# Shared expert of a MoE block, one core: the down projection of a chunk of tokens laid between the gate-up steps of the next chunk

## What was changed

The hardware loops over the chunks are replaced by lists written out, on all engines. In numbers:

- PE: `shared_gate_up(c, m)` for six steps as before; after each step of chunk c, four of the 24 down units of chunk c - 1 (`UNITS`, tile after tile: n = 0, 1, 2, 3). Chunk 0 has no down units between; those of chunk 7 follow at the end. The transposes read the attention output in place.
- Two sets of `hTs`, `xT` and gathered rows `ys`, used in turn. The two `sgs` buffers now lie in `xstage` and `off_diag`, tensors of earlier stages.
- POOL: tokens of chunks 0 and 1 are split ahead of the stage; then per chunk gathers, residual adds, split of chunk c + 2. The copies of attention output and row numbers are gone.
- DVE: tiles 0 and 1 of chunk c - 1 are weighed behind steps 3 and 4 of chunk c (two instructions each), tiles 2 and 3 behind step 5, then one sum of 128x1024 with the residual in place of four of 128x256. `CS`, the steps of `comb_step` per chunk, goes from 12 to 9.
- SP: load of the residual of c + 1 and store of c both once chunk c is complete, as before; there is still one `resid` and one `fin`.

```diff
-        hTs_r = halves("hTs", (JC + 1) * 512, JC + 1, 512)
-        aos = part(CT * KD, CT)
-        ysidx = sb("ysidx", [P, CT, 2], u32)
+        ys = [part(CT * 2 * D, CT, 2) for _ in range(2)]
+        hTs_r = [halves(f"hTs{i}", (JC + 1) * 512, JC + 1, 512) for i in range(2)]
+        xT_r.append(halves("xT1", DC * 512, DC, 512))
...
+        CS = 2 * CT + 1
+        SM = JC + 1
+        UNITS = [(n, m) for n in range(CT) for m in range(SM)]
...
+            for c in range(NCH):
+                if c + 1 < NCH:
+                    load_resid(c + 1)
+                sp.wait_ge(comb_step, START + (c + 1) * CS)
+                sp.dma_start(out_t[:, c * CT:(c + 1) * CT, :], fin).then_inc(out_stored, 16)
...
+            def split_tokens(c):
+                if c >= 2:
+                    pool.wait_ge(sgu_done, START + (c - 1) * SM)
+                high, low = xT_r[c % 2]
...
+            def gather_outputs(c):
...
+                if c >= 2:
+                    pool.wait_ge(comb_step, START + (c - 1) * CS)
...
+            split_tokens(0)
+            split_tokens(1)
+            for c in range(NCH):
+                gather_outputs(c)
+                add_residual(c)
+                if c + 2 < NCH:
+                    split_tokens(c + 2)
...
+            def shared_gate_up(c, m):
+                if m == 0:
+                    pe.wait_ge(xT_split, c * 2 + 2)
+                if m >= 2 and m < JC:
+                    pe.wait_ge(smul_done, c * SM + (m - 1))
+                elif c and m == JC:
+                    pe.wait_ge(smul_done, c * SM)
+                elif c:
+                    pe.wait_ge(smul_done, c * SM - (1 + m))
...
+            def shared_down(c, units):
+                for n, m in units:
+                    if n == 0:
+                        pe.wait_ge(slow_done, c * SM + (m + 1))
+                    if n == 0 and m == JC:
+                        pe.wait_ge(aoT_low, START + c + 1)
+                    if c and m == 0 and n % 2 == 0:
+                        pe.wait_ge(comb_step, START + (c - 1) * CS + (2 * n + 3))
...
+            for c in range(NCH):
+                for m in range(SM):
+                    if m == JC:
+                        transpose_heads(c)
+                    shared_gate_up(c, m)
+                    if c:
+                        shared_down(c - 1, UNITS[CT * m:CT * (m + 1)])
+            shared_down(NCH - 1, UNITS)
...
+            OUTPUT_AT = {3: 0, 4: 1}
...
+                    if c and m in OUTPUT_AT:
+                        for k in range(2):
+                            weigh_output(c - 1, OUTPUT_AT[m], k)
                 low(JC)
...
+                if c:
+                    for n in range(2, CT):
+                        for k in range(2):
+                            weigh_output(c - 1, n, k)
+                    add_resid(c - 1)
+            for n in range(CT):
+                for k in range(2):
+                    weigh_output(NCH - 1, n, k)
+            add_resid(NCH - 1)
```

158 lines of the change are left out of this document (64 added, 94 removed).

## The program it belongs to

```
x_flat = xn.reshape(b * s, d)                      # 4096 x 256
gu = einsum('td,dm->tm', x_flat, shared_w_up_gate) # 256 -> 2 * 704
gate, up = split(gu, [704])
shared = einsum('tm,md->td', silu(gate) * up, shared_w_down)
...
y[tok] += w * out_buf[e_flat, pos]                 # two expert rows per token
out = einsum('bsk,dk->bsd', ao, Wout) + bout       # ao: 64 numbers per token
result = x + (xn + out) + (y + shared)
```

## Where the time went without the edit

| | |
|---|---|
| median of 3 runs | 1806.66 us (1804.5 to 1807.19) |
| profiled execution, its own time | 1801.61 us |
| its span | 1799.9 us |
| of it the shared stage, first gate-up matmul to end | 1563.0 to 1799.9 |
| busy over the span | PE 92%, DVE 84%, ACT 81%, POOL 62% |
| mean granted TensorE clock | 0.977 |

### One profiled run, no edit

The page is one execution under the profiler, slowest core; times in us unless marked ns, Lnnn a source line. Parts: engine busy times, 40 slices in busy tenths (PEclk is TensorE's granted clock), DMA queues, the critical chain, the costliest instruction groups (busy, mean ns, idle before and its releaser), DMA issues.

```text
span 1799.9 us, 33525 instructions
## 1 busy us (share of the span) xinstructions
PE 1658.4 (92%) x9092; PEld 739.2 (41%) x9092; DVE 1514.7 (84%) x4279; ACT 1457.7 (81%) x2723; POOL 1121.8 (62%) x1045
## 2 busy tenths in 40 slices
PE   6989999999999999999999999999976878899897
PEld 5732222222222222222222222222246877877776
DVE  5876789999999999999999999999967675555555
ACT  4689999999999999999999999999965555423131
POOL 2203467777777777777777777776655501666564
PEclk9999999999999999999999999999988998999998
DMA  4511111121211212122111211111154533212131
GB/s 135 202 51 59 40 40 52 56 57 49 56 49 57 57 50 57 48 58 57 49 57 48 58 53 53 52 47 41 44 167 130 150 100 118 85 55 91 49 93 58
DMA packets 74726, 127.22 MB, mean 71 GB/s; under 512 B 21824, under 2 KB 43200, under 8 KB 74688
## 3 DMA queue, kind: packets, MB, share of 16 engines
q0 software_dynamic: 31744, 69.27, 14.0%
q1 hardware_dynamic: 42944, 57.53, 9.8%
HBM read 86.85 MB, written 35.65 MB: 68 GB/s over the span
## 4 chain that ended last, share of the span: by engine, by line
ACT 52%; issue 14%; PE 13%; DVE 10%; POOL 3%; DMA 1%; ACTq 1%; DVEq 0%; POOLq 0%
ACT arena L967 31%; ACT arena L980 18%; PE ps L809 7%; PE ps L768 4%; POOL arena L679 3%; ACT arena L984 1%; DVE hTe_low L1419 1%; DVE hTs_low L1488 1%; PE ps L779 1%; DMA arena<-slot_outputs,ysidx 1%; DVE xTe_low L1407 1%; DVE arena L1413 1%; ACT hTe_high L1051 1%; DVE arena L1326 1%; DVE arena L1256 1%
## 5 line engine op out<-in xcount | busy, mean ns | idle before, releaser
L615 POOL DMA_INDIRECT arena<-kv_rows,gidx x800 | 848.7, 1061 | 319.3 <-issue 226.3
L768 PE MATMUL ps<-arena,w2t 128*64 128x512 f32 x4096 | 946.8, 600 | 21.9 <-ACT arena L980 8.3
L967 ACT ACTIVATE arena<-arena 128x256 f32<-128x256 f32 x1696 | 804.7, 651 | 1.9 <-DVE arena L1246 1.9
L1256 DVE TENSOR_SCALAR arena<-arena 128x256 f32<-128x256 f32 x2400 | 746.0, 370 | 23.0 <-PE ps L768 20.7
L980 ACT ACTIVATE arena<-ps,b 128x1024 f32<-128x1024 f32 x512 | 639.7, 1250 | 5.5 <-PE ps L768 5.4
L768 PEld LDWEIGHTS ps<-arena,w2t 128*64 128x64 f32 x4096 | 273.3, 136 | 682.8 <-issue 577.1
L779 PE MATMUL ps<-arena,w3win 128*32 128x512 f32 x2048 | 272.8, 605 | 10.5 <-DVE arena L1267 10.3
L1092 ACT ACTIVATE arena<-ps 128x512 f32<-128x512 f32 x40 | 24.0, 599 | 152.9 <-PE ps L809 152.9
L779 PEld LDWEIGHTS ps<-arena,w3win 128*32 128x32 f32 x2048 | 40.3, 108 | 220.0 <-issue 180.1
L601 POOL DMA_INDIRECT slot_inputs<-xstage,istage x64 | 76.1, 1189 | 87.3 <-issue 70.4
L809 PE MATMUL ps<-xTe_high,wug_high 128*112 128x256 f32 (+1 forms) x240 | 77.5, 323 | 54.3 <-DVE xTe_low L1407 54.2
(11 more groups left out here) (144 smaller groups left out, 2020.3 us busy)
## 6 DMA issues: line engine op xcount, KB each, us to landing
arena<-kv_rows,gidx POOLq DMA_INDIRECT x800
slot_inputs<-arena SPq DMA_DIRECT2D x16, 640.0 KB, 3.9
arena<-slot_inputs SPq DMA_DIRECT2D x40, 256.0 KB, 3.2
slot_outputs<-arena SPq DMA_DIRECT2D x40, 256.0 KB, 2.1
xn<-in_L_attn_x_dram SPq DMA_DIRECT2D x16, 256.0 KB, 2.9
xstage<-xn SPq DMA_DIRECT2D x16, 256.0 KB
arena<-in_L_attn_x_dram SPq DMA_DIRECT2D x8, 512.0 KB, 3.8
out_dram<-arena SPq DMA_DIRECT2D x8, 512.0 KB, 4.6
```

Source lines behind the costliest of these rows:

```text
L615: pool.indirect_dma_start(out=kvg[:, h, r, :], out_offset=None, in_=kv_dram, in_offset=bass.IndirectOffsetOnAxis(ap=gidx[:, h, r:r + 1], a ...
L768: last = nc.tensor.matmul(ps_l2(s)[v * G2:(v + 1) * G2, u, :], w2t[:, :], r1[:, s % R1, 4 * u + 2 * v:4 * u + 2 * v + 2, :], start=True, s ...
L967: last = nc.scalar.activation(r1[:, s % R1, k, :], hneg_now, ACT.Relu, bias=hb_now[:, at:at + 1])
L1256: row = nc.vector.tensor_scalar(r1[:, s % R1, k, :], hneg_now, hb_now[:, at:at + 1], 0.0, ALU.add, ALU.max)
```

## Timing with the edit

The edit saved 1.4% of the run time.

The prediction was 1773.4 us, with a range from 1767.5 to 1791. The changed kernel has a median of 1779.3 us (1775.85 to 1786.36, four runs), and the kernel before, on the same chip, 1805.58 (1803.63 to 1807.19). The ratio is 0.986, 95% interval 0.9827 to 0.9892: faster by 26 us, where 33 were forecast. In a second comparison the same code had 1777.44 us and a ratio of 0.9846 (0.9832 to 0.9859). The profiled execution took 1786.36 us, span 1784.6, and is the longest of the four.

What follows compares the result with a forecast made beforehand. PE was taken as the limit, 24.1 us of work in a 29 us chunk. Without waits and low clock the span falls 33.3 us to 1766.6, execution 1768.3, plus 5.1 to the median: 1773.4 us, range 1767.5 to 1791.

Steps and rivals of the forecast that it cites:

- what bounded the kernel: Shared stage: PE nearest its limit, 24.1 us of work in a 29 us chunk, 5.0 lost to waits and low clock.
- a change of matmul kind: PE, 12 switches per chunk between gate-up and down matmuls: nothing lost, 0 taken, upper end 9 us.
- the lock: Chunk's end: DVE differences reading SBUF twice can't run beside POOL's adds; two take 5.16 us, the larger part of lateness.
- the chain at the chunk's end: After the last gate-up step ACT, DVE, ACT, DVE work in turn while PE idles; part of why `hTs_low` is late.
- Rival 1: Combined chunks: two DVE instructions lose 2.7 us in one gate-up step, PE waits, clock falls; 17.5 us, to 1791; chance 0.14.
- rival 2: Adds and split both stop PE, so a chunk loses 5.0 us twice: 34.1 us per chunk, 1843 us; chance 0.05.
- better still: Beyond the 5.5 us slack, POOL isn't in its adds when the last differences of a chunk run.
- the first chunk: 0.2 us: Chunk 0's last differences meet POOL's first adds in chunk 1: 0 to 3 us, 0.2 taken.
- The slack of 5.5 us: Last activations ready 1.4 us after the chunk boundary, used at 6.9 us; POOL's lock adds at most 5.1 us.
- the early split: 0.3 us: End of experts: splitting chunk 1's tokens there may delay a difference pair, 0 to 2.7 us, 0.3 taken.
- the tail: 19.0 us: Kernel's end: last residual's load, adds, sum and store end 19.0 us behind the last combined chunk, at 1766.1.
- signs of being wrong: PE waiting mid-chunk, matmul starts over 0.12 and 0.23 us apart at changes, or the stage's first matmul later than 1563.5.

Runs made afterwards that it cites:

- small_adds: Kernel before the change with POOL's two residual adds cut to 8 of 256 columns, residual left out of most output: 1773.07 us, ratio 0.9817.
- no_lag: Changed kernel with each chunk's down projection right behind its own gate-up again, new buffers and POOL order kept: 1786.51 us, ratio 0.9893.
- again: Changed kernel run once more with nothing altered, for spread and a second profile: 1777.44 us, ratio 0.9846.
- both: Changed kernel with chunk 1's token split put behind the last experts and the last chunk's residual load, adds and stores untied: 1770.29 us, ratio 0.9799.

## Afterwards

### Why the prediction was right, and where it was not

*Right: what bounded the kernel.* PE as the limit, 24.1 us of work in a chunk, the waits for `hTs_low` and the low clock behind them as the loss. From first to last matmul it took 193.3 us against 192.8. Matmuls lie 0.12 and 0.23 to 0.24 us apart, the clock is 1.00, and POOL's adds begin 9.2 us behind a chunk's boundary (1651.76, the boundary at 1642.60), forecast 8.6. Boundaries are 24.16 us apart (1642.60 and 1666.76).

*Right: a change of matmul kind costs nothing* (bounds 0 to 9 us, 0 taken), by the row at 1598.47.

*Right, and stronger than told: the lock.* `small_adds` gives 0.9817 without any of the change, so nearly all of what PE lost went with the adds. The prediction gave the lock "the larger part" and left some of it to the chain at the chunk's end; 0.3 us a chunk is what was left of that. In the change the lock is still there, on other instructions, and is absorbed:

```profile
1655.15 2.04 DVE L1528 TENSOR_TENSOR hTs_low<-off_diag,hTs_high 128x512 fp32r<-128x512 f32 x1
1658.72 0.69 DVE L1541 TENSOR_TENSOR off_diag<-off_diag,ps 128x512 f32<-128x512 f32 x1 [1.54 <-ACT off_diag L1113]
1659.33 1.90 DVE L1528 TENSOR_TENSOR hTs_low<-xstage,hTs_high 128x512 fp32r<-128x512 f32 x1
...
1654.23 2.40 POOL L688 TENSOR_TENSOR arena<-arena,bout 128x1024 f32<-128x1024 f32 x1
1656.58 1.50 POOL L665 CAST xT_high<-xT 128x1024 fp32r<-128x1024 f32 x1
1658.26 2.42 POOL L667 TENSOR_TENSOR xT_low<-xT,xT_high 128x1024 fp32r<-128x1024 f32 x1 [0.18 <-POOL xT_high L665]
```

Both differences lose over a microsecond, one to the bias add, one to the token split, and PE doesn't wait: with 4.16 us between two gate-up steps the next product is still in time. Rival 1 (two collisions in one step) and rival 2 had the right mechanism, but it didn't reach PE in any combined chunk.

*Right in sum, but for several reasons.* The prediction took all waits away by the dependence that the lag removes, with the moved adds as "better still". By the runs the lag is the smaller part: writing the loops out, for which the prediction had no term, gives 7.8 us, buffers and POOL's order some 12 more (`no_lag` 19.5 in all), the lag 8 to 9. Because the forecast went by what PE's work costs without waits, it didn't have to know this.

*Wrong, the first chunk: 0.2 us.* It costs nearly nothing or 5 us (18.3 us to the first down matmul in the result, 23.2 in `again`), some 3.4 by where POOL's adds fall and some 1.5 by the lower clock that the stage can begin with. The slack of 5.5 us that the step went by is that of the combined chunks; in chunk 0 the steps come each 2.7 us. The term should have been 0.2 to 5.

*Wrong, the early split: 0.3 us.* The traces with it show the experts 2 to 4 us longer, and the locked pair with PE's wait of 2.3 us behind it. The step said that the pair had "about a microsecond of other DVE and ACT work behind it before PE waits", but DVE's next instruction is the token difference `xTe_low` that PE wants at once. How much of the 2 to 4 us this is stays open, since `both` had 249.1 us without it; that the wait comes with the early split is shown by its being in all six profiles with it and in no other.

*Wrong, the tail: 19.0 us, measured 21.2* (from 1763.4, the end of the last down unit between gate-up steps, which is 8.64 us ahead of the last down matmul's end). The load and the adds are as forecast, within 0.4 us; the missing term is the wait of `fin` for its store, issued just behind the load and landed 5.1 us later (median of the page's DMA row; 4.6 before). The step listed what the load waits for and not what the output buffer waits for. Another 0.7 us are the last store, 4.1 us in place of 3.35.

*The sum, and some luck.* The forecast gained 33.3 us; two comparisons gave 26.3 and 28.6. So 5 to 7 us less, and the three terms together (tail 2.2, experts 2 to 4, first chunk 0 to 5) cover that. By span, the profile of `again` is 11.5 us above the forecast (1778.1 against 1766.6): 3.9 ahead of the stage, 4.8 in the first chunk, 0.5 in the other matmuls, 2.2 in the tail. That its median, 1777.44, is only 4.0 us above the forecast comes of a step that was wrong and helped: the prediction added 5.1 us because the profiled execution of the kernel before lay that far under its median, but in the changed kernel it lay above it, by 7.1 us in the first comparison and 2.4 in the second. One of the prediction's own signs of being wrong did show: the stage's first matmul starts later than 1563.5, at 1578.8 and in `again` at 1567.2, by the experts and in the first case the gather. The 13-us gather is in the profiled execution; the other three took 6 to 10 us less, so it hardly moves the median.

### What to carry over

A wait of TensorE on a helper engine may be nothing that the helper does: here GpSimd's adds, which nobody waited for, doubled the length of VectorE's differences, and cutting them down to 8 columns showed in one experiment where 33 us were. A lag of a whole chunk between producer and consumer made such collisions harmless here, and the fine interleaving wasn't needed for it; but two thirds of the gain came without the lag, from the loops written out and from buffers and an order that take GpSimd's adds off the chunk's end. So run the parts of a change by themselves before naming the one that paid. Look at the first chunk and the last, which the lag doesn't cover. Where transfers move behind a new point, list for each buffer both who fills and who empties it: with a single output buffer VectorE waited 5.3 us at the end for a store, and the sum came 2.2 us behind the adds. And a profiled execution can lie well off the median of its kernel, to either side: add such a distance to a forecast only as a range.

### What the runs showed of the hardware

- The exclusion of the two engines holds in both directions and for VectorE's weighing too. A difference of 0.69 us took 1.75 to 3.53 us beside an add, a weighing of 0.48 us with both tensors in SBUF took 2.06 and 2.13, and GpSimd's second add took 2.69 to 2.75 us where a difference had slipped in ahead of it and 2.40 where none had. VectorE's weighing with one tensor in PSUM kept its 0.47 us. The Trainium skill, "SBUF — State Buffer", section "Who interferes with whom", says so of two SBUF inputs; the runs agree, and the locked difference of 3.53 us ended 0.55 us after the add that it met.
- One gather of one row table in some 10400, over thirteen profiles, took 13.38 us, all others under 3.9, with VectorE waiting 13.7 us for it.
- Writing out five engines' loops of eight turns gave 7.8 us between the medians (ratio 0.9959, 0.9946 to 0.9972), of which the two profiles show 3.5 in a stage of 237 and none in the stages ahead.
